# The second product of attention in fp32 instead of in split fp16

### Which function is being tuned?

```python
q = _heads(query @ Wq.T + bq)
k = _heads(key @ Wk.T + bk)
v = _heads(value @ Wv.T + bv)
scores = jnp.einsum('bhqd,bhkd->bhqk', q, k) / np.sqrt(D_HEAD).astype(np.float32)
idx = jnp.arange(S)
local = jnp.abs(idx[:, None] - idx[None, :]) <= WINDOW // 2
scores = jnp.where(local[None, None, :, :], scores, -jnp.inf)
attn = jax.nn.softmax(scores, axis=-1)
ctx = jnp.einsum('bhqk,bhkd->bhqd', attn, v)
ctx = ctx.transpose(0, 2, 1, 3).reshape(B, S, D_MODEL)
return ctx @ Wo.T + bo
```

### What was edited?

The exponentials stay fp32 and go to TensorE as they are, as the stationary operand; V with its column of ones is stored once, in fp32, 17 columns a head. Per batch, 64 fp32 matmuls of 17 columns stand for 128 fp16 ones of 34. `probabilities_hi`, `probabilities_lo` and `values_lo` go; `half_context` reads the sums from PSUM without adding two halves first; `split_values` writes V in one instruction of DVE. Buffers of `PT` are freed by the second product (`av_done`) instead of by the split, and the banks of the product by the last multiplication of `half_context`. The diff, cut:

```diff
-        avs = flat(TM)[:, 8 * 2 * SPAN:8 * 2 * SPAN + HEADS * HV].rearrange("p (a h d) -> p a h d", a=2, h=8)
         tq = sT_hi[:, 0, :].bitcast(F32)
         tk = sT_hi[:, 1, :].bitcast(F32)
-        P_hi = one(sT_lo)[:, 0:8 * 2 * SPAN].rearrange("p (n h q) -> p n h q", n=4, h=2)
         qh = one(sT_lo)[:, 8 * 2 * SPAN:8 * 2 * SPAN + 1024]
-        P_lo = flat(ew_raw).bitcast(F16).rearrange("p (n h q) -> p n h q", n=4, h=2)
         qs = flat(H_hi)[:, 0:1024]
 
         alone = [qa[:, n, :] for n in range(3)] + [pc_raw[:, 0:2 * S].bitcast(F16)]
         kh = [flat(H_lo)[:, n * 1024:n * 1024 + 1024] for n in range(2)]
         kl = [flat(stage).bitcast(F16)[:, n * 1024:n * 1024 + 1024] for n in range(2)]
-        V2 = [flat(t)[:, 0:2 * HEADS * 2 * HV].rearrange("p (n d) -> p n d", d=2 * HV) for t in (ew_hi, ew_lo)]
-        vt = prod[:, 1, :]
+        V2 = [flat(t).bitcast(F32)[:, 0:2 * HEADS * HV].rearrange("p (n d) -> p n d", d=HV) for t in (ew_hi, ew_lo)]
...
-            def values_lo(b, par):
-                pool.wait_ge(v_hi_done, b + 1)
-                nc.gpsimd.tensor_tensor(V2[par][:, :, HV:HV + DH], vt.rearrange("p (n d) -> p n d", d=DH),
-                                        V2[par][:, :, 0:DH], ALU.subtract).then_inc(v_ready, 1)
...
-            def probabilities_hi(b, n):
-                act.wait_ge(exp_done, 8 * b + n + 1)
-
-                since(act, av_done, 8 * b + n - 3)
-                nc.scalar.activation(P_hi[:, n % 4, :, :], PT[:, n % 4, :, :], ACT.Copy).then_inc(p_hi_done, 1)
-
             def attend(b, par):
                 for n in range(8):
                     act.wait_ge(sT_done, 8 * b + n + 1)
 
-                    since(act, p_split, 8 * b + n - 3)
+                    since(act, av_done, 8 * b + n - 3)
                     nc.scalar.activation(PT[:, n % 4, :, :], ps[:, 0:2, 0:2 * SPAN], ACT.Exp).then_inc(exp_done, 1)
-                    if n >= 1:
-                        probabilities_hi(b, n - 1)
...
             def split_values(b, par):
 
                 dve.wait_ge(v_done, b + 1)
-                step.inc(nc.vector.scalar_tensor_tensor(
-                    vt.rearrange("p (k n) -> p k n", k=2), ps[:, 4, :].rearrange("p (k n) -> p k n", k=2), 1.0 / WS,
-                    rows[:, R_BV:R_BV + D].unsqueeze(1).broadcast_to([P, 2, D]), ALU.mult, ALU.add))
-                step.wait()
-                vh = vt.rearrange("p (n d) -> p n d", d=DH)
-                nc.vector.tensor_copy(V2[par][:, :, 0:DH], vh).then_inc(v_hi_done, 1)
+                o, i = (t.rearrange("p (k h) d -> p k h d", k=2) for t in
+                        (V2[par][:, :, 0:DH], ps[:, 4, :].rearrange("p (n d) -> p n d", d=DH)))
+                bias = rows[:, R_BV:R_BV + D].rearrange("p (h d) -> p h d", d=DH)
+                nc.vector.scalar_tensor_tensor(o, i, 1.0 / WS, bias.unsqueeze(1).broadcast_to([P, 2, HEADS, DH]),
+                                               ALU.mult, ALU.add).then_inc(v_ready, 1)
...
             def half_context(b, half):
 
                 dve.wait_ge(av_done, 8 * b + 4 * half + 4)
-                for qt in range(2):
-                    last = nc.vector.tensor_reduce(
-                        avs[:, qt, :, :], ps[:, 6 + qt, 0:8 * 2 * HV].rearrange("p (h s d) -> p h d s", h=8, s=2),
-                        AX.X, ALU.add)
-                last.then_inc(av_read, 1)
-                dve.wait_ge(av_read, 2 * b + half + 1)
-                step.inc(nc.vector.reciprocal(rc[:, :, :], avs[:, :, :, DH]))
+                av = ps[:, 6:8, 0:8 * HV].rearrange("p a (h d) -> p a h d", d=HV)
+                step.inc(nc.vector.reciprocal(rc[:, :, :], av[:, :, :, DH]))
                 step.wait()
                 for qt in range(2):
                     last = nc.vector.tensor_tensor(
-                        cx[:, qt, half * P:half * P + P].rearrange("p (h d) -> p h d", h=8), avs[:, qt, :, 0:DH],
+                        cx[:, qt, half * P:half * P + P].rearrange("p (h d) -> p h d", h=8), av[:, qt, :, 0:DH],
                         rc[:, qt, :].unsqueeze(2).broadcast_to([P, 8, DH]), ALU.mult)
-                last.then_inc(cx_ready, 1)
-
-            def probabilities_lo(b, n):
-                dve.wait_ge(p_hi_done, 8 * b + n + 1)
-                nc.vector.tensor_tensor(P_lo[:, n % 4, :, :], PT[:, n % 4, :, :], P_hi[:, n % 4, :, :], ALU.subtract)\
-                    .then_inc(p_split, 1)
...
             def values(b, par, n):
 
                 g, jp = n // 2, n % 2
-                pe.wait_ge(p_split, 8 * b + n + 1)
+                pe.wait_ge(exp_done, 8 * b + n + 1)
                 if n % 4 == 0:
 
                     since(pe, av_read, 2 * b + n // 4)
                 for jj in range(2):
                     h = 4 * g + 2 * jp + jj
-                    w = slice((h % 8) * 2 * HV, (h % 8 + 1) * 2 * HV)
+                    w = slice((h % 8) * HV, (h % 8 + 1) * HV)
                     v = [V2[par][:, kt * HEADS + h, :] for kt in range(2)]
 
                     for bank, full, q_full, part, q_part, rows_part in (
                             (6, 0, slice(0, P), 1, slice(SPAN, SPAN + WINDOW), slice(WINDOW, P)),
                             (7, 1, slice(SPAN + WINDOW, 2 * SPAN), 0, slice(P, SPAN), slice(0, WINDOW))):
-                        for first, p in ((True, P_hi), (False, P_lo)):
-                            nc.tensor.matmul(ps[:, bank, w], p[:, n % 4, jj, q_full], v[full], start=first,
-                                             stop=False, skip_group_check=True)
-                        for end, p in ((False, P_hi), (True, P_lo)):
-                            last = nc.tensor.matmul(ps[rows_part, bank, w], p[:, n % 4, jj, q_part], v[part],
-                                                    start=False, stop=end, skip_group_check=True)
+                        nc.tensor.matmul(ps[:, bank, w], PT[:, n % 4, jj, q_full], v[full], start=True, stop=False,
+                                         skip_group_check=True)
+                        last = nc.tensor.matmul(ps[rows_part, bank, w], PT[:, n % 4, jj, q_part], v[part],
+                                                start=False, stop=True, skip_group_check=True)
                 last.then_inc(av_done, 1)
```

More of the change, by code:

```diff
@@ L343, in two_layers @@
         tq_done, tk_done, qh_done, kh_done = sem("tq_done"), sem("tk_done"), sem("qh_done"), sem("kh_done")
-        alone_zero, alone_loaded, v_hi_done = sem("alone_zero"), sem("alone_loaded"), sem("v_hi_done")
+        alone_zero, alone_loaded = sem("alone_zero"), sem("alone_loaded")
         q_ready, k_ready, v_ready = sem("q_ready"), sem("k_ready"), sem("v_ready")
@@ L348, in two_layers @@
         sT_done, exp_done = sem("sT_done"), sem("exp_done")
-        p_hi_done, p_split, av_done, av_read = sem("p_hi_done"), sem("p_split"), sem("av_done"), sem("av_read")
-        cx_ready, cx_turned, c_hi_done, c_split = sem("cx_ready"), sem("cx_turned"), sem("c_hi_done"), sem("c_split")
+        av_done, av_read = sem("av_done"), sem("av_read")
+        cx_turned, c_hi_done, c_split = sem("cx_turned"), sem("c_hi_done"), sem("c_split")
         o_done, x_added = sem("o_done"), sem("x_added")
@@ L680, in attend @@
                     keys_lo(b + 2, par)
-                    values_lo(b + 2, par)
             pool.wait_ge(pc_split, 3)
@@ L689, in _ @@
             keys_lo(0, 0)
-            values_lo(0, 0)
             fetch(2, 0)
@@ L696, in _ @@
             keys_lo(1, 1)
-            values_lo(1, 1)
             for b in range(B):
@@ L1005, in attend @@
                     query_turn_hi(b + 2, par)
-                probabilities_hi(b, 7)
                 if within(b + 2):
@@ L1508, in _ @@
             for par in range(2):
-                nc.vector.memset(V2[par][:, :, DH], 1.0)
-                last = nc.vector.memset(V2[par][:, :, DH + HV], 0.0)
+                last = nc.vector.memset(V2[par][:, :, DH], 1.0)
             step.inc(last)
@@ L1570, in half_context @@
                     last = nc.vector.tensor_tensor(
-                        cx[:, qt, half * P:half * P + P].rearrange("p (h d) -> p h d", h=8), avs[:, qt, :, 0:DH],
+                        cx[:, qt, half * P:half * P + P].rearrange("p (h d) -> p h d", h=8), av[:, qt, :, 0:DH],
                         rc[:, qt, :].unsqueeze(2).broadcast_to([P, 8, DH]), ALU.mult)
-                last.then_inc(cx_ready, 1)
-            def probabilities_lo(b, n):
-                dve.wait_ge(p_hi_done, 8 * b + n + 1)
-                nc.vector.tensor_tensor(P_lo[:, n % 4, :, :], PT[:, n % 4, :, :], P_hi[:, n % 4, :, :], ALU.subtract)\
-                    .then_inc(p_split, 1)
+                last.then_inc(av_read, 1)
             def turn_maxima(b):
@@ L1624, in attend @@
                 for n in range(8):
-                    if n >= 2:
-                        probabilities_lo(b, n - 2)
                     if n == 7:
@@ L1651, in attend @@
                     query_turn_lo(b + 2, par)
-                probabilities_lo(b, 6)
```

(15 more changed lines are left out.)

### What did one profiled run look like?

How to read it: one execution, slowest core, us unless ns; L and a number is a source line. 1 busy time by engine, 2 the same in 40 slices (tenths; PEclk the granted TensorE clock), 3 DMA queues, 4 the chain that set the end, 5 groups by cost and what they waited for, 6 DMA issues and landing times.

```text
span 1106.4 us, 22297 instructions
## 1 busy us (share of the span) xinstructions
PE 874.6 (79%) x7596; PEld 656.5 (59%) x7597; DVE 729.5 (66%) x1559; ACT 471.9 (43%) x748; POOL 503.6 (46%) x483
## 2 busy tenths in 40 slices
PE   4267476788888888225899989898999898999995
PEld 3234355676666677212566756665777655678884
DVE  6985878555555555657837585866766476857774
ACT  4667734455455555521423433252444522223332
POOL 4858245455675552577535261624111233014631
PEclk9578569899999999755878897897999988999998
DMA  6264224465455566645111120202000001012210
GB/s 249 70 193 142 86 85 118 127 231 156 128 176 157 155 143 129 215 139 162 39 49 49 38 74 14 76 27 68 1 10 11 20 22 56 25 53 80 93 51 20
DMA packets 52400, 103.33 MB, mean 93 GB/s; under 512 B 8624, under 2 KB 31152, under 8 KB 52208
## 3 DMA queue, kind: packets, MB, share of 16 engines
q1 hardware_dynamic: 35920, 57.62, 15.9%
q0 software_dynamic: 16416, 44.85, 15.3%
HBM read 70.72 MB, written 29.62 MB: 91 GB/s over the span
## 4 chain that ended last, share of the span: by engine, by line
PE 52%; DVE 20%; issue 11%; POOL 10%; ACT 4%; DMA 2%; DVEq 0%; SPq 0%; ACTq 0%; POOLq 0%
PE ps L1898 13%; PE ps L1899 12%; PE ps L1900 12%; POOL HT L644 8%; DVE X L1596 3%; DVE act_s L1461 2%; PE ps L2205 2%; PE ps L2202 2%; PE ps L2049 2%; DVE nm L1537 1%; PE ps L2152 1%; PE ps L2024 1%; PE ps L2149 1%; PE ps L2172 1%; DVE big L1198 1%
## 5 line engine op out<-in xcount | busy, mean ns | idle before, releaser
L631 POOL DMA_INDIRECT HT<-h_rows,decs x160 | 154.3, 964 | 144.5 <-PE ps L2024 83.3
L644 POOL DMA_INDIRECT HT<-y_rows,slot_of x128 | 133.5, 1043 | 72.8 <-issue 36.0
L996 ACT ACTIVATE TM<-ps 128x768 f32<-128x768 f32 x64 | 51.9, 811 | 172.9 <-PE ps L2182 172.9
L906 ACT ACTIVATE stage<-ps 128x1024 f16<-128x1024 f16 x80 | 80.7, 1011 | 30.6 <-PE ps L2024 30.6
L1537 DVE TENSOR_REDUCE nm<-ps 128x4 f32<-128x768 f32 x64 | 61.0, 953 | 44.9 <-PE ps L2152 44.8
L1898 PE MATMUL ps<-big,stage 128*128 x320 | 88.9, 278 | 0.3 <-ACT stage L906 0.3
L1899 PE MATMUL ps<-big,stage 128*128 x320 | 88.8, 278 | 0.0
L1900 PE MATMUL ps<-big,stage 128*128 x320 | 88.4, 276 | 0.0
L1596 DVE SCALAR_TENSOR_TENSOR X<-HT,weight_of,X 128x256 f32 (+1 forms) x128 | 66.8, 522 | 23.6 <-DMA HT<-y_rows,slot_of 14.4
L1898 PE MATMUL ps<-big,H_hi 128*128 (+1 forms) x272 | 74.7, 275 | 3.4 <-DVE H_lo L1728 1.9
L656 POOL TENSOR_TENSOR stage<-big,H_lo 128x1024 f16<-128x1024 f32 x8 | 18.0, 2245 | 127.3 <-ACT H_lo L971 127.2
(11 more groups left out here) (393 smaller groups left out, 2767.3 us busy)
## 6 DMA issues: line engine op xcount, KB each, us to landing
y_rows<-HT SPq DMA_DIRECT2D x80, 256.0 KB, 2.6
ew_raw<-in_wexp SPq DMA_DIRECT2D x14, 384.0 KB, 3.5
qa<-in_wexp SPq DMA_DIRECT2D x13, 384.0 KB, 3.4
TM<-in_wrest SPq DMA_DIRECT2D x9, 480.0 KB, 3.9
pc_raw<-in_wexp SPq DMA_DIRECT2D x7, 384.0 KB, 3.6
HT<-h_rows,decs POOLq DMA_INDIRECT x160
ew_raw<-in_wrest SPq DMA_DIRECT2D x5, 480.0 KB, 4.6
TM<-in_ctx SPq DMA_DIRECT2D x4, 512.0 KB, 8.2
```

The costliest lines, as they stand in the source:

```text
L631: nc.gpsimd.indirect_dma_start(out=G[:, s % BODY, 2 * D * j:2 * D * j + 2 * D], out_offset=None, in_=h_rows, in_offset=bass.IndirectOffset ...
L644: nc.gpsimd.indirect_dma_start(out=Z[:, (g // 2) * TOP_K + k, :], out_offset=None, in_=y_rows, in_offset=bass.IndirectOffsetOnAxis(ap=slot ...
L906: nc.scalar.activation(gT[:, q % 2, :], ps16[q % 2], ACT.Copy).then_inc(gt_done, 1)
```

### What were the times without the change?

| what | before |
|---|---|
| time, median of 3 runs (lowest to highest) | 1101.35 us (1097.42 to 1102.46) |
| profiled execution, its own time / its span | 1108.07 / 1106.4 us |
| busy over the span: PE, DVE, ACT, POOL | 874.6, 729.5, 471.9, 503.6 us |
| 614 to 663 us, one batch, busy: PE, DVE, ACT, POOL | 43.59, 34.60, 19.30, 22.11 us |
| the same, granted TensorE clock | 0.93 of full |
| one call of `values` (16 matmuls) between the query projection and the next transposes, from its first matmul's start to that of the first transpose | 677.66 to 678.97 us |

### What did the forecast say?

It took a 48.8 us chain per batch, through PE's work and POOL's gathers, to bound attention; five batches giving 10 us and the others 6 us made 16 us off 1101.35: 1085 us, range 1066 to 1106 us.

### Faster or slower?

The edit cost 4.4% of the run time.

| what | before | changed |
|---|---|---|
| median of 4 runs (lowest to highest) | 1101.9 us (1097.42 to 1105.05) | 1151.1 us (1143.37 to 1158.74) |
| ratio to before, 95% interval | | 1.0442 (1.0392 to 1.0491) |
| span of the profiled execution | 1106.4 us | 1157.0 us |
| busy over the span: PE, DVE, ACT, POOL | 874.6, 729.5, 471.9, 503.6 us | 955.0, 649.4, 424.8, 486.9 us |
| mean granted TensorE clock | 0.876 | 0.858 |

The change made the kernel 4.4% slower. DVE, ACT and POOL lost work, as meant; PE gained 80 us of busy time with the same number of records in the trace (7596 matmuls both times). A record is one instruction as the trace has it.

What follows compares the result with a forecast made beforehand.

Steps and rivals of the forecast that it cites:

- the cost of a call of the second product: In attention on PE: a call of `values`, 1.31 us for 16 matmuls, would last 1.1 to 1.5 us, no change.
- the longer fp32 load: On PE: an fp32 weight load of 128 columns costs some 0.1 us more than an fp16 one; 64 columns half that.
- half as many: In calls of `values`: fp32 needs half as many weight loads as fp16, offsetting each load's extra 0.1 us or half that.
- five batches: Batches on the chain of POOL's gathers: each gives back 2 us, 10 us in all.
- the first and the last three: Batches without gathers, with DVE, ACT and PE in turn on their path: perhaps 2 us each, 6 us.
- the relief of DVE, ACT and POOL: Work removed per batch in attention, mostly beside the chain; about 2 us a batch on it, 16 us in sum.
- the shorter chain over POOL's root: Attention's 48.8 us chain per batch loses a copy (0.8 us), reductions and a cast (some 1.2 us).
- The other side that it named: Unhidden fp32 weight loads lengthen 64 calls of `values` by 0.6 us each: 38 us, ending at 1123 us; slower had chance 0.13.

### Why was the prediction wrong?

It forecast 1085 us, 16 us faster; the kernel took 1151.1 us, 49 us slower than 1101.9.

**The main cause.** The fp32 matmuls on TensorE. With everything of the change kept but these, and the 128 fp16 matmuls a batch back in their place, the kernel took 1084.05 us: they cost 67 us. One fp32 matmul runs as two weight loads and two matmuls on TensorE, so 64 of them are 128 instructions, as many as before, and nothing was saved in number. Each of these is dearer: with all loads 128 columns wide an instruction took 0.112 us in fp32 and 0.025 us in fp16, at the full clock. In the change's own order, in which two loads of 128 columns and two of 64 alternate, four took 0.55 us for 0.31 us, and 0.87 us for 0.39 us at half clock. A call of the second product rose from 1.3 to 2.2 us and from 1.6 to 3.5 us, eight times a batch, and a batch from 49 or 50 to 54.7 us with PE busy in 54.2 of them.

**The step that failed** was the cost of a call of the second product, put at 1.1 to 1.5 us, that is no change. The prediction had the longer fp32 load nearly right for one load of 128 columns, 0.1 us more (measured 0.112 against 0.025 us), but applied it to "half as many" loads. The rows that it read held the correction: the scan's timeline shows two records for one matmul of the program, which has 256 moving columns, and the prediction took them for two matmuls of 128. Sixteen loads a call, eight of them 0.1 us and eight 0.05 us longer, would have been 1.2 us more a call; 0.9 us was measured at full clock and 1.9 us at half. The 0.9 us come out of the loads' spacing: eight of 128 columns are 0.087 us dearer each, and eight of 64 columns 0.027 (0.055 against 0.028 us). A slip beside it: the sum counts five batches and "the first and the last three", nine where the kernel has eight; its 16 us is eight times 2.

**The clock.** The price was read at the full clock alone. Two batches after the change had a granted clock of 0.81, so a part of them ran at 1.2 GHz, where a call cost 1.9 us more than before. Over 490 to 900 us of the profiled runs the clock was 0.85 before, 0.82 with the change and 0.89 with the fp16 matmuls back. The mean of the whole kernel was 0.858 to 0.873 in the four runs with the change and 0.883 to 0.890 in the four with fp16 back. So the clock was lower with the fp32 matmuls, and what that alone cost isn't separated. The fp32 stream pays for a low clock nearly in full: pairs of 128 columns went from 0.33 to 0.54 us.

**What held: the gain.** The prediction gave the relief of DVE, ACT and POOL 16 us, some 2 us a batch. With that relief alone the kernel went from 1101.73 to 1084.05 us, 18 us. How much of this came from the shorter chain over POOL's root, as argued, and how much from the clock, 0.89 for 0.85 in attention, wasn't measured apart. Put the other way, in the changed kernel, giving DVE and ACT their work on the probabilities back cost 14 us (1165.15 us).

**The other side that it named**, fp32 loads that aren't hidden at 0.6 us a call, was the right mechanism with too small a price, as it too counted half the loads; it ended at 1123 us.

**From the calls to the kernel's time.** Of the 256 places in attention where a load of 64 columns follows one of 128, 47 ran at the lower clock level with the change and 5 with the fp16 matmuls back. By these shares a call took an estimated 2.4 us against 1.3 us, 74 us for the 64 calls, of which 67 us appeared in the time. Two things pull apart there and aren't separated: PE had some 5 us of idle time a batch with fp16 and half a microsecond with fp32, and its other matmuls ran at the lower clock too.

**What the order of widths costs.** With only the order of the fp32 matmuls changed, for each head both of 128 columns and then both of 64, the time fell from 1151.1 to 1098.13 us. So most of the loss could be had back without giving up fp32, out of a price that the fp16 kernel pays as well: four fp16 instructions took 0.31 us in alternation and 0.10 us at one width. Each change of the loads' width adds 0.11 us at the full clock, in fp32 and in fp16. It isn't the second write into the same columns of a PSUM bank: from the last load of 128 columns to the first of 64 it is 0.22 us whether the next matmul writes the same bank (the change) or another (the new order). With these spacings a call adds up: in fp32, 8 x 0.11 + 8 x 0.055 + 8 changes x 0.11 = 2.2 us; in fp16, 8 x 0.025 + 8 x 0.028 + 8 x 0.11 = 1.3 us. The new order has four changes a call instead of eight, and its loads of 64 columns for the two halves of the rows start 7 ns apart. That is 0.6 us a call at full clock, 40 us for 64 calls; the rest of the 53 us goes along with a clock of 0.89 in attention instead of 0.82. Why a change of width costs this much stays open.

### What carries over to other kernels?

Count the records of a line in the trace against the matmuls that the program issues before costing a data type: here an fp32 matmul was two loads and two matmuls, so "half as many, half as wide" was as many, and a load of 128 columns over four times as dear as in fp16. Where the moving side is short (17 or 34 columns), cost a matmul by its weight load and by what the load has to wait for, at both levels of the clock. And look at the order of matmuls that alternate in width: count the changes, 0.11 us each here, and put narrow ones that write different rows side by side. Regrouping the eight instructions of a head was worth 53 us of 1151, more than the whole change had to gain.

### What did the runs show of the hardware?

- In fp16, the load of 64 columns was recorded longer than that of 128. The kernel before:

```profile
L2205 PEld LDWEIGHTS ps<-ew_hi,big x128: 106/106/128, 546.6 to 859.1; 128*64 128x64 f16 x128
L2205 PEld LDWEIGHTS ps<-ew_hi,ew_raw x128: 109/109/155, 546.6 to 859.1; 128*64 128x64 f16 x128
```

  Medians of 106 and 109 ns stand against 95 and 98 ns for the full width. In fp32 it is the other way round, 136 ns for 64 columns and 189 ns for 128. The Trainium skill, "TensorE: Matmul & The Clock Gate", section "Weight-path perf modes — Fast Weight Load (FWL) and DoubleRow", says that a fast load is used where there are 128 weights and the type isn't fp32, four times faster in theory (a figure for fp8) and about twice as measured there. The trace agrees with the condition, by these rows. On the size, 0.112 us an instruction in fp32 against 0.025 us in fp16, with all loads 128 wide, is a factor of 4.5, but not all of it is the fast load: two loads of 64 columns, which by that condition are not fast in either type, start 0.055 us apart in fp32 and 0.028 us in fp16, a factor of 2. The 2.2 that is left, an estimate, agrees with the twice.
- A change of the width of the weight loads, from 128 columns to 64 or back, added 0.11 us at 2.4 GHz, in fp32 and in fp16, whichever bank was written.
- Two fp32 loads of 64 columns whose matmuls write different halves of the rows started 7 ns apart, against 0.055 us where a matmul's two loads go to the same half.
- An fp32 stream with one width ran at 0.112 us an instruction, 269 cycles at 2.4 GHz for a load of 128 columns, and doubling the moving columns added only 0.03 us to four instructions in alternation.
- Widening the loads from 64 to 128 columns, which takes the changes of width away, made the kernel faster in both types: by 27 us in fp32 and 29 us in fp16.
